# Second expert layer with the tokens standing in TensorE and the weights moving

### What does this kernel compute?

```python
def _L0_ffn_ref(x, Wr, br, W1, b1, W2, b2):          # x normalized, D 1024, D_FF 4096, N_EXP 8
    xf = x.reshape(-1, D)
    expert_idx = jnp.argmax(xf @ Wr.T + br, axis=-1)
    h = relu(einsum('td,efd->etf', xf, W1) + b1[:, None, :])
    y = einsum('etf,edf->etd', h, W2) + b2[:, None, :]
    return y[expert_idx, arange(xf.shape[0])]        # added to the residual x
...
x = x + attn(layernorm(x))
x = x + ffn(layernorm(x))
```

### What was edited?

The second layer has 128 tokens (twice) or 64 tokens of the hidden layer standing, and W2 moving in halves of 512 features. Results land by tokens. For the 64 tokens, one half of the features uses array columns 0 to 63 and the other columns 64 to 127, both into one bank. Three banks take the first layer in turn, five hold the sums of the second, which run through all four W2 pieces. W2 is laid out anew by the host. The bias of the second layer, now along the free axis, is loaded per expert as 128x1536 floats and added by VectorE. The result transposes are gone. Lists have units of 64 and 320 tokens in each round; the third gather takes 64 rows and the third scatter 128 half rows of 512 floats. The last expert goes through its chunks of tokens one after the other, the others piece by piece.

```diff
-FIRST = 320
-CAP = 384
+COLS = 320
+CHUNKS = ((0, 128), (128, 128), (256, 64))
+YB = ((0, 1), (2, 3), (4,))
+MID = 5
+NMID = 3
...
+            def chunk_sums(eg, ch, w2, i):
+                t0, n = CHUNKS[ch]
+                for jj in range(8):
+                    j = 8 * i + jj
+                    for h in range(2):
+                        lo = h * n if n < P else 0
+                        mm = e.matmul(PS[lo:lo + n, YB[ch][h % len(YB[ch])], :], HB[:, j, t0:t0 + n],
+                                      w2[:, jj, h * 512:(h + 1) * 512],
+                                      start=(j == 0), stop=(j == NF - 1), tile_position=(0, lo))
+                        if j == NF - 1 and (n == P or h == 1):
+                            mm.then_inc(pY, 1)
+                if i < 3 and ch == NCH - 1:
+                    mm.then_inc(pPC, 1)
...
-                    b = chunk_bank(NCK * eg + k)
+                    if m >= NMID:
+                        e.wait_ge(aCH if m % 2 == 0 else vCH, (m - NMID) // 2 + 1)
                     for kc in range(DC):
-                        mm = e.matmul(PS[:, b, 0:cols], w1[:, kc, (k % 8) * P:(k % 8 + 1) * P],
-                                      XGF[:, eg % 2, kc, 0:cols], start=(kc == 0), stop=(kc == DC - 1))
+                        mm = e.matmul(PS[:, MID + m % NMID, 0:COLS], w1[:, kc, (k % 8) * P:(k % 8 + 1) * P],
+                                      XGF[:, eg % 2, kc, :], start=(kc == 0), stop=(kc == DC - 1))
                     mm.then_inc(pCH, 1)
-                    if k in (5, 13, 21):
-                        next(turn_y, None)
-                for dc in range(DC):
-                    ...
-                    for j in range(NF):
-                        if dc == 0:
-                            e.wait_ge(vCH if j % 2 == 0 else aCH, NCK // 2 * eg + j // 2 + 1)
-                        mm = e.matmul(PS[:, b, 0:cols], w2[:, j, (dc % 2) * P:(dc % 2 + 1) * P],
-                                      HB[:, j, 0:cols], start=(j == 0), stop=(j == NF - 1))
+                e.wait_ge(vCH, NF // 2 * (eg + 1))
+                e.wait_ge(aCH, NF // 2 * (eg + 1))
+                if eg > 0:
+                    e.wait_ge(vY, NYB * eg)
+                order = [(i, ch) for i in range(4) for ch in range(NCH)]
+                if ei == NE - 1:
+                    order.sort(key=lambda ic: ic[1])
+                w2 = {}
+                for i, ch in order:
+                    if i not in w2:
+                        w2[i] = load_piece(NPC * eg + 4 + i).rearrange("p (j d) -> p j d", j=8)
+                    chunk_sums(eg, ch, w2[i], i)
+                    if ch == NCH - 1 and i < 3:
                         next(turn_x, None)
...
+            def results(eg):          # VectorE
+                ...
+                        e.wait_ge(pY, NYB * eg + k)
+                        ...
+                        e.tensor_tensor(to, PS[:, b, :], B2[eg % 2][:, add:add + 512],
+                                        ALU.add).then_inc(vY, 1)
...
+                if i == 5:            # SyncE, in load_piece
+                    ...
+                    e.dma_start(out=B2[eg % 2], in_=b2b[eg % NE]).then_inc(sB2[eg % 2], 16)
...
-            e.dma_start(out=PAD[:], in_=idxd.rearrange("(p a) o -> p (a o)", p=P)).then_inc(sIX, 16)
-            e.wait_ge(sIX, 16)
+            e.dma_start(out=flat[0:64, :], in_=lists).then_inc(sIX, 16)
+            e.dma_start(out=flat[64:P, 0:NE * UNITS - 1], in_=lists[:, 1:NE * UNITS]).then_inc(sIX, 16)
+            e.wait_ge(sIX, 32)
             e.wait_ge(vM, MARK["lg", NR - 1, 3])
+            e.wait_ge(vHF, 2)
```

More of the change, by code:

```diff
@@ L23 @@
 NE = 8
-FIRST = 320
-CAP = 384
-NCH = CAP // 128
-ROUNDS = 1 - (FIRST - TOK) // CAP
-STRIDE = ROUNDS * CAP
+COLS = 320
+CHUNKS = ((0, 128), (128, 128), (256, 64))
+NCH = len(CHUNKS)
+ROUNDS = -(-TOK // COLS)
+UNITS = ROUNDS * COLS // 64
 NPC = 8
-NCK = 40
 NF = 32
+YB = ((0, 1), (2, 3), (4,))
+NYB = 5
+MID = 5
+NMID = 3
 NSLOT = 5
@@ L68 @@
 PLAIN = (18, 2, 2, 2)
-LAST_BANKS = (6, 4, 0)
 ALL_BANKS = (7, 6, 5, 4, 3, 2, 1, 0)
@@ L85, in build_nc @@
     wrt = din("wrt", [P, 8, 8]); brb = din("brb", [P, 8])
-    b1c = din("b1c", [P, 256]); b2c = din("b2c", [P, 64])
+    b1c = din("b1c", [P, 256]); b2b = din("b2b", [NE, P, 1536])
     w1t = din("w1t", [NE, 1024, 4096]); w2t = din("w2t", [NE, 1024, 4096])
@@ L94, in build_nc @@
     c_cnt0 = din("c_cnt0", [P, 8]); c_desc = din("c_desc", [P, 8])
-    c_pad = din("c_pad", [P, NE * STRIDE // P], I32)
+    c_pad = din("c_pad", [P, NE * UNITS], I32)
     out_t = nc.dram_tensor("out_t", [TOK, 1024], F32, kind="ExternalOutput").ap()
@@ L99, in build_nc @@
     w2b = nc.dram_tensor("w2b", [NE, 1024, 4096], BF16).ap()
-    idxd = nc.dram_tensor("idxd", [NE * STRIDE, 1], I32).ap()
+    idxd = nc.dram_tensor("idxd", [64 * NE * UNITS, 1], I32).ap()
     with ExitStack() as st:
@@ L153, in build_nc @@
         BQS = S("BQS", [P, 8], F32); BKS = S("BKS", [P, 8], F32); BV = S("BV", [P, 8], F32)
-        B1C = S("B1C", [P, 256], F32); B2C = S("B2C", [P, 64], F32)
+        B1C = S("B1C", [P, 256], F32)
         IOT16 = S("IOT16", [P, 16], I32)
         DESC = S("DESC", [P, 8], F32)
-        PAD = S("PAD", [P, NE * STRIDE // P], I32)
+        PAD = S("PAD", [P, NE, UNITS], I32)
+        HALF = S("HALF", [P, NE, ROUNDS], I32)
         SLI = S("SLI", [P, 1], I32); SLA = S("SLA", [P, 1], I32); SLB = S("SLB", [P, 1], I32)
-        CN0 = S("CN0", [P, 8], F32); CNF = S("CNF", [P, 8], F32); CN1 = S("CN1", [P, 8], F32)
-        RKL = S("RKL", [P, 8], F32); CMX = S("CMX", [P, 1], I32)
+        CN0 = S("CN0", [P, 8], F32); CNF = S("CNF", [P, 8], F32)
+        CMX = S("CMX", [P, 1], I32)
         ZERO = S("ZERO", [P, 512], BF16)
@@ L170, in build_nc @@
         XGT = AR[:, 0:3072].rearrange("p (c d) -> p c d", c=NCH)
[L171 to L176, removed]
+        XGF = AR[:, 3072:8192].rearrange("p (a c t) -> p a c t", a=2, c=DC)
+        HB = AR[:, 8192:18432].rearrange("p (j t) -> p j t", j=NF)
+        XRF = XR[:].rearrange("p a d -> p (a d)")
+        YT = [VB[:].rearrange("p c t -> p (c t)").bitcast(F32),
+              XN2[:].rearrange("p a d -> p (a d)").bitcast(F32)]
+        YC = [XRF[:, 3072 + i * 512:3584 + i * 512] for i in range(2)]
+        B2 = [XRF[:, i * 1536:(i + 1) * 1536] for i in range(2)]
         RING = [WR[:, g, :, :].rearrange("p c m -> p (c m)") for g in range(4)]
@@ L190, in build_nc @@
         sC1 = sem("sC1"); sC2 = sem("sC2")
-        sPAD = sem("sPAD"); sIDS = sem("sIDS"); sIX = sem("sIX"); sPC = [sem(f"sPC{i}") for i in range(NSLOT)]; sGA = [sem(f"sGA{i}") for i in range(NCH)]; sSC = [sem("sSC0"), sem("sSC1")]
+        sPAD = sem("sPAD"); sIDS = sem("sIDS"); sIX = sem("sIX"); sPC = [sem(f"sPC{i}") for i in range(NSLOT)]; sGA = [sem(f"sGA{i}") for i in range(NCH)]; sSC = [sem("sSC0"), sem("sSC1")]; sB2 = [sem("sB20"), sem("sB21")]
         pM = sem("pM"); vM = sem("vM")
@@ L197, in build_nc @@
         vSL = sem("vSL"); vS = sem("vS")
-        pGT = sem("pGT"); pCH = sem("pCH"); pYT = sem("pYT"); vCN = sem("vCN")
-        vGT = sem("vGT"); vCH = sem("vCH"); aCH = sem("aCH"); vYT = sem("vYT")
+        pGT = sem("pGT"); pCH = sem("pCH"); pPC = sem("pPC"); pY = sem("pY"); vCN = sem("vCN")
+        vGT = sem("vGT"); vCH = sem("vCH"); aCH = sem("aCH"); vY = sem("vY"); vHF = sem("vHF")
         blk = E(nc.Block())
@@ L204, in build_nc, with wait_piece @@
             (BV, bvc), (IDF, c_identf), (GMB, c_gmb), (TRI, c_tri), (ONEB, c_onesb), (ONEF, c_onesf),
-            (WRT, wrt), (BRB, brb), (B1C, b1c), (B2C, b2c), (BO, bob),
-            (IOT16, c_iota16), (CNT, c_cnt0), (DESC, c_desc), (PAD, c_pad), (CN0, c_cnt0),
+            (WRT, wrt), (BRB, brb), (B1C, b1c), (BO, bob),
+            (IOT16, c_iota16), (CNT, c_cnt0), (DESC, c_desc), (CN0, c_cnt0),
         ]
         N_INA = 16 * len(first_loads)
-        N_INB = 16 * len(later_loads)
+        N_INB = 16 * (len(later_loads) + 1)
         MARK = {}
-        def piece_done(u):
+        def wait_piece(e, u):
             eg, i = divmod(u, NPC)
-            return NCK * eg + (8 * i + 8 if i < 4 else NF + 2 * (i - 4) + 2)
+            if i < 4:
+                e.wait_ge(pCH, NF * eg + 8 * i + 8)
+            elif i < 7:
+                e.wait_ge(pPC, 3 * eg + i - 3)
+            else:
+                e.wait_ge(pY, NYB * (eg + 1))
         def further_rounds(e, one_round):
@@ L476, in gather_tp @@
             def gather_tp(eg):
-                for ch in range(NCH):
-                    g = NCH * eg + ch
+                for ch, (t0, n) in enumerate(CHUNKS):
                     e.wait_ge(sGA[ch], 16 * (eg + 1))
-                    if g >= 2:
-                        e.wait_ge(vGT, g - 1)
                     for c in range(DC):
-                        mm = e.transpose(bf(4 + g % 2)[:, c * P:(c + 1) * P],
-                                         XGT[:, ch, c * P:(c + 1) * P], IDB[:])
```

(180 more changed lines are left out.)

8 lines of the change are left out of this document (removed).

### What did one profiled run look like?

How to read it: one execution, slowest core, us unless ns; L and a number is a source line. 1 busy time by engine, 2 the same in 40 slices (tenths; PEclk the granted TensorE clock), 3 DMA queues, 4 the chain that set the end, 5 groups by cost and what they waited for, 6 DMA issues and landing times.

```text
span 2746.2 us, 31568 instructions; the slowest of 8 cores (2727.7 to 2746.2 us)
## 1 busy us (share of the span) xinstructions
PE 2201.7 (80%) x10600; PEld 830.3 (30%) x10600; DVE 580.8 (21%) x1309; ACT 2068.2 (75%) x2746; POOL 145.9 (5%) x201
## 2 busy tenths in 40 slices
PE   5868787877777787878777877767675899999997
PEld 2212122212111222111121211101111677777775
DVE  4322122222111222222122211101011122222221
ACT  2999999999999999999999999999995111111110
POOL 0000000000000000000100000000000011111000
PEclk9797676768667675756586677555565899999999
DMA  9999999999999999999500000120001588888872
GB/s 198 130 108 115 120 126 123 121 119 123 116 122 121 125 120 119 117 120 118 74 20 0 20 1 20 35 99 12 0 12 44 181 263 253 253 254 252 255 243 73
DMA packets 38165, 324.57 MB, mean 118 GB/s; under 512 B 8784, under 2 KB 9680, under 8 KB 25712
## 3 DMA queue, kind: packets, MB, share of 16 engines
q0 software_dynamic: 16224, 157.39, 48.2%
q1 hardware_dynamic: 21056, 164.98, 18.5%
q10 hardware_dynamic: 720, 0.08, 0.0%
HBM read 443.70 MB, written 159.73 MB: 220 GB/s over the span
## 4 chain that ended last, share of the span: by engine, by line
ACT 46%; PE 38%; issue 12%; DVE 1%; DMA 1%; another core or an unknown queue 0%; POOL 0%; ACTq 0%; DVEq 0%; POOLq 0%; SPq 0%
ACT EA L578 22%; ACT EB L578 20%; PE PS L529 10%; PE PS L541 10%; PE PS L447 9%; PE PS L276 5%; ACT EA L574 2%; ACT EB L574 2%; PE PS L403 1%; PE PS L297 1%; PE PS L378 1%; PE PS L503 1%; DMA XA<-x 0%; PE PS L484 0%; PE PS L393 0%
## 5 line engine op out<-in xcount | busy, mean ns | idle before, releaser
L447 PE MATMUL PS<-AR 64*128 64x512 bf16 x4096 | 1095.9, 522 | 448.9 <-ACT EA L578 241.6
L578 ACT ACTIVATE EA<-PS 128x1536 bf16<-128x1536 f32 x580 | 957.6, 1651 | 29.9 <-PE PS L447 25.4
L578 ACT ACTIVATE EB<-PS 128x1536 bf16<-128x1536 f32 x580 | 858.6, 1480 | 30.0 <-PE PS L447 29.1
L447 PEld LDWEIGHTS PS<-AR 64*128 64x128 bf16 x4096 | 171.1, 99 | 1137.7 <-issue 1135.1
L276 PE MATMUL PS<-XLT,WR 128*128 128x512 bf16 x768 | 297.5, 476 | 6.0 <-DVE VB L743 2.1
L626 ACT ACTIVATE AR<-PS,B1C 128x320 bf16<-128x320 f32 x128 | 67.5, 527 | 226.3 <-PE PS L529 226.3
L541 PE MATMUL PS<-AR,WR 128*128 128x320 bf16 x1664 | 229.9, 299 | 0.0
L529 PE MATMUL PS<-AR,WR 128*128 128x320 bf16 x1600 | 224.0, 301 | 1.0 <-DVE AR L884 1.0
L632 ACT ACTIVATE XR<-PS,B2C 128x320 f32<-128x320 f32 x32 | 16.9, 527 | 270.7 <-PE PS L541 270.7
L541 PEld LDWEIGHTS PS<-AR,WR 128*128 128x128 bf16 x1664 | 162.1, 98 | 61.9
L529 PEld LDWEIGHTS PS<-AR,WR 128*128 128x128 bf16 x1600 | 157.3, 98 | 62.4 <-issue 1.3
(11 more groups left out here) (118 smaller groups left out, 1238.7 us busy)
## 6 DMA issues: line engine op xcount, KB each, us to landing
w1b<-w1t POOLq DMA_DIRECT2D x64, 1024.0 KB, 19.2
w2b<-w2t POOLq DMA_DIRECT2D x64, 1024.0 KB
WR<-w2b SPq DMA_DIRECT2D x26, 2048.0 KB
WR<-w1b SPq DMA_DIRECT2D x25, 2048.0 KB
XA<-w1b SPq DMA_DIRECT2D x7, 2048.0 KB, 10.0
XA<-w2b SPq DMA_DIRECT2D x6, 2048.0 KB, 10.1
XA<-x SPq DMA_DIRECT2D x16, 512.0 KB, 52.4
XR<-x SPq DMA_DIRECT2D x16, 512.0 KB, 44.2
```

Source lines behind the costliest of these rows:

```text
L447: mm = e.matmul(PS[:, (n % 2) * 4 + i, :], kb[w % 2][hp:hp + 64, gb // 2, t0 * P:(t0 + 1) * P], QB[w % 2][hp:hp + 64, ga // 2, :], start=T ...
L578: e.activation(EO[n % 2][:, 0:size * 512], scores, AF.Exp, accum_out=ZC[:, w % 2, r, i:i + 1]).then_inc(aE, 1)
```

### How fast was the old version?

| what | value |
|---|---|
| time, median of 3 | 2743.15 us (2742.09 to 2745.97) |
| time of the profiled execution | 2747.8 us |
| its span on the slowest core (7) | 2746.2 us |
| spans of all cores | 2727.7 to 2746.2 us |
| PE busy over the span | 2201.7 us (80%) |
| PE busy in 2200 to 2690 us | all of it |
| granted TensorE clock, 2050 to 2110 us (end of attention) | 0.50 |
| granted TensorE clock, 2200 to 2690 us (experts) | 1.00 |
| DMA share and rate, 2550 to 2620 us | 0.81, 251 GB/s |
| waits of PE for a weight piece from 2050 us on | none listed |
| SyncE's waits for slots freed by L529 and L541 | 294.9 and 240.5 us |

### What happened to the run time?

The edit saved 0.66% of the run time.

The changed kernel takes 2726.61 us (median of four, 2726.34 to 2727.78) against 2744.56 us for the kernel before: ratio 0.9934, 95% interval 0.9922 to 0.9947, or 18.0 us less.

What follows compares the result with a forecast made beforehand. TensorE alone was taken to carry the chain from about 2140 us to 2726 us, and after it the tail. Terms -18 + 7 + 3 - 9 + 1.5 = -15.5 us gave 2727 us, range 2715 to 2739 us.

Steps and rivals of the forecast that it cites:

- result transposes of seven experts: Expert chain on TensorE: the float32 result transposes, three times 0.87 us for each of seven experts, go: -18 us.
- stop between the layers, eight times: Between an expert's two layers: layer 2 waits for the last hidden chunk, 0.87 us eight times, +7 us.
- changes of array mode and what is left in the two layers: Expert layers: changing between whole and half array, eight times per expert, guessed at +3 us.
- tail after the last matmul: Kernel end: of 7.7 us, one addition and one scatter of half the bytes remain, some 1.5 us: -9 us.
- start, from attention's last exponential to the first expert matmul: Before the first gather: the second list load and the half-row indices add +1.5 us.
- The second layer costs the same: Layer 2: if a pair takes one matmul's time, 160 x 512 columns equal the old 256 x 320, 34.8 us.
- strongest rival, halves in turn: Layer 2: column halves take turns, 7 us more per expert, 56 us in all, near 2783 us; slower had 0.11.

### Why was the prediction right, term by term?

The forecast was 15.5 us less, near 2727 us; the kernel took 2726.6 us, 18.0 us less than the kernel before. The main cause: 168 float32 transposes of results (seven experts, 24 each) left a stretch in which TensorE never stops, 18.3 us, and the eighth expert's 24, with two full scatters, left the tail, 8.0 us. What the new layout costs, a stop between the layers and the changes of array mode (between whole and half array), took 13 us of that back.

| term | forecast, us | measured, us | from |
|---|---|---|---|
| result transposes of seven experts | -18 | -18.3 | 7 x 3 x 0.87; put back alone they lengthen seven experts by 2.62 each |
| stop between the layers, eight times | +7 | +9.1 | 8 x 1.14, by which an expert is shorter without the stop |
| changes of array mode and what is left in the two layers | +3 | +3.9 | rest of 586.5 to 581.2 from the first expert matmul to the last |
| tail after the last matmul | -9 | -8.0 | 19.9 to 11.9 |
| start, from attention's last exponential to the first expert matmul | +1.5 | -1.6 | 39.7 to 38.1, means over eight cores |
| sum | -15.5 | -14.9 | |

**The second layer costs the same: right, and it was the condition of the whole forecast.** 160 x 512 columns are 256 x 320, if two half-array matmuls on different columns share their time; the layer took 34.8 us before and 35.3 us after. The forecast inferred that from halves of the rows in attention's scores, by 318 ns for each where one alone would need 427 ns. The start times in the trace before are the better evidence: there the two halves start 6 ns apart. With both halves put on the same columns, and so into the same rows of their bank, each matmul took 227 ns instead of 119, and the kernel 2782.8 us: the forecast had put its strongest rival, halves in turn, near 2783 us. The Trainium skill, "TensorEngine Tiling (Array Packing)", section Theoretical Speedup, gives up to 2x for a dimension of at most 64; the trace agrees with 227 / 119 = 1.91x.

**The transposes cost their full length: right.** In the kernel before TensorE was busy for all of 2200 to 2690 us, so nothing could hide them. Putting 168 of them back alone, into the first layers of seven experts, raised the time to 2747.3 us, not distinguishable from the kernel before. This is nearly the net gain by coincidence of terms: the tail's gain remained in that run, and the stop and the mode changes used it up.

**The stop between the layers: right, 2 us too small.** The second layer's first matmul waits for the last hidden chunk, which ScalarE needs 0.54 us to empty, and TensorE idles 0.98 us. The forecast took 0.87 us from the idle time of a like stop at the end. When the first eight steps waited only for the chunks that they read, the stop vanished, an expert was 1.14 us shorter, and two executions took 2717.55 and 2718.57 us.

**Changes of array mode: too small.** The guess of 3 us for eight experts was 0.4 us each. Undoing the last expert's order of work adds six changes of mode to its second layer, and lengthened that layer by 0.69 us: 0.115 us per change, or 0.9 us for an expert with eight. The kernel after has 57 changes (eight in each of seven experts, one in the last), which at that price are 6.6 us, an estimate. The other 2.7 us come back elsewhere in the layers, in part because 160 matmuls at 0.216 us are 34.6 us where 256 at 135.8 ns were 34.8 us, and because the third group of gathered tokens is now transposed in 0.34 us and not 0.45 us. So the +3.9 us in the table is close to the guess, but not for the reason given. The Trainium skill, "TensorEngine Tiling (Array Packing)", section Key Properties, says that changing the mode drains TensorE; the trace agrees as far as each change costs time.

**The start: wrong sign.** The forecast counted what was added, a second list load and the half-row indices, and put it at +1.5 us. From the list load to the first gather the mean over the eight cores went from 3.9 to 4.4 us, 0.5 us more (1.1 us more on the slowest core's traces, 2126.61 to 2129.83 and 2119.93 to 2124.26). It missed that the third gather and its transposes are what the first expert waits for. From the first gather to the first expert matmul a mean of 8.87 us became 7.33 us. Of these 1.5 us, the rows gathered account for 0.9 us (with 128 rows in the third gather again it was 8.21 us), and narrower transposes (1.01 to 0.58 us) and their copy (0.69 to 0.42 us) for 0.7 us. The slowest core gained more, 9.92 to 7.36 us: there alone the third gather was usable 5.4 us after its issue, where the mean before was 4.3 us. The remaining 0.6 us of the table's -1.6 lie before the list load. There the change took two VectorE steps out of the ranking of the tokens, which the forecast did not count: on the slowest cores that stretch went from 0.81 us (2119.99 to 2120.80) to 0.26 us (2113.85 to 2114.11).

**The tail: right, 1 us too large.** From TensorE's end to the last scatter's issue 7.8 us became 1.6 us, and from there to the end 12.2 us became 10.3 us. With the last expert worked piece by piece the tail was 13.8 us in the mean of the cores, still 6.1 us shorter than before. What the transposes and the scatters each took of it was read from the traces; no run put the last expert's transposes back.

**What the stages do not give.** They add to -14.9 us, the metric moved by -18.0 us. Taken as means over the eight cores of the two profiled executions, the stages give -1.6, -5.2 and -8.3 us, and the spans fell by 14.7 us (2736.8 to 2722.1): nothing is missing there. Over more executions the mean of the spans went from 2738.0 us (ten before) to 2721.3 us (four after), or -16.7 us, so some 2 us are differences between executions, which these two traces do not show. The slowest core lay 5.8 us above that mean before and 3.9 us after. In the profiled executions that spread is there at the end of attention: the cores began their last exponentials between 2081.5 and 2099.4 us before and 2088.3 and 2094.1 us after, with means of 2090.9 and 2091.4 us. So another 2 us are the spread of the cores, which is there before the changed stage; why it was smaller is open.

That the forecast came within a microsecond is partly luck. Its sum was 2.5 us short of the measured change, and it started from 2743.15 us where the measured median before is 2744.56 us. Within the sum, -3 us on the start stood against +2 us on the stop, +1 us on the mode changes and +1 us on the tail, and the spread of the cores and of the executions came on top.

### What carries over to other kernels?

Where TensorE is busy without a gap, as in this expert stage, work that only turns results round (here 2.6 us per expert) is paid in full, and making the matmul deliver the wanted orientation is worth it if the number of columns that move stays equal; a leftover of 64 tokens keeps it equal only when its two halves stand on different columns (here 2726.6 against 2782.8 us). Count what the new orientation adds: a layer that sums over all of the last one's output need not wait for all of it before its first matmul (1.14 us per expert here), and whole and half array should alternate rarely. At both ends of a stage look at the last item, not at the list of added steps: here the last gather and what followed the last matmul set the time there.

### What was not expected of the hardware?

- A change between 128x128 and 128x64 matmuls cost 0.115 us (0.69 us for six more), half the time of a 512-column matmul at full clock (0.216 us).
- A gather of 128 rows, of which only 64 were read, held the transposes until 4.4 us after its issue (4.3 us in the mean of the cores) and made the start 0.9 us longer than one of 64 rows.
- One first layer, from the second expert on, took 34.88 or 34.89 us (added transposes left out) in every trace of the kernel after and of the experiments, while the cores' arrival from attention spreads over 6 to 18 us; in an eight-core kernel of this kind a change of a few microseconds is better read from the stage than from the slowest core.
